# Comparison rows kept in PSUM, sheaf pairs transposed four at once, packed node-wise products, GAT counting without pacing

### What is the reference?

```
# L0: two GAT layers (3 heads of 32, then 1 of 32), then a linear layer
e = leaky_relu(a_s[src] + a_d[dst]); p = exp(e - segment_max(e, dst)[dst])
out = segment_sum(h[src] * p / segment_sum(p, dst)[dst], dst)
# L1: two GCN layers (16 -> 32 -> 16) with batch norm and relu between them
out = segment_sum((x @ W)[src] * dinv[src] * dinv[dst], dst) + b
# L2: sheaf; per edge two reflections from a small network of the pair of ends
h = relu(concat([a, b]) @ W1.T + b1);  v = h @ W2.T + b2      # (a,b) and (b,a)
F = I - 2 v v^T / |v|^2;  out = x - scatter(msg_s, src) - scatter(msg_d, dst)
# L3: tensor product of node and edge features, summed by src
m = silu(einsum('ei,ej,ijh->eh', x[dst], edge_attr, W)) @ W_lin;  agg = segment_sum(m, src)
```

### Which lines change?

- The row `iota` is copied once per stage into a PSUM bank, and the comparisons read it there. In the sheaf and product stages the small 0/1 tile `oh_hi` is written to that bank too, so the wide multiply reads it from PSUM.
- In the sheaf stage four of a group's five pairs are transposed at once (128 columns of SBUF) and the fifth alone. The hidden layer becomes five products of 128 columns, with a copy of the weights for each position, zero elsewhere. The transposes of the next group are issued ahead of the hidden layer of this one, and the vectors have a bank of their own.
- Five of the node-wise products (16- or 32-wide inputs) go through `packed_linear`: eight or four node columns in one transpose, and a block-diagonal weight tile.
- In the GAT stages GpSimd no longer signals every five gathers and VectorE no longer waits for it.

```diff
+def packed_linear(k, name, src, w, out, K, M):
+    pack, most = P // K, 4
+    columns = [(at, min(pack, NT - at)) for at in range(0, NT, pack)]
+    batches = [columns[n:n + most] for n in range(0, len(columns), most)]
...
+                v.memset(wide[:, :, :], 0.0).then_inc(cleared, 1)
...
+                for g in range(pack):
+                    s.dma_start(wide[g * K:(g + 1) * K, g, :], w).then_inc(laid, 16)
...
+                        mm = pe.transpose(pT[n % 2][0:count * K, e * P:(e + 1) * P],
+                                          src[:, at:at + count, :].rearrange("p g f -> p (g f)"), k.ident[:, :])
...
+                        mm = pe.matmul(pO[n % 2][:, e * pack * M:(e * pack + count) * M], tT[n % 2][0:count * K, e, :],
+                                       wide[0:count * K, 0:count, :].rearrange("p g m -> p (g m)"),
+                                       start=True, stop=True)
...
@@ gather_column_loop, histograms, count_in_group, gat_gather
-        if begun and t % GRP == 0:
-            g.sem_inc(begun, 1)
...
+    iota = c.ps(name + "_iota", [P, P])
...
+        v.tensor_copy(iota[:, :], k.iota[:, :]).then_inc(cleared, 1)
...
-            landed(start + first + 1)
...
-                                bc(k.iota[:, :], [P, m, P], 1), ALU.is_equal).then_inc(ready, 1)
+                                bc(iota[:, :], [P, m, P], 1), ALU.is_equal).then_inc(ready, 1)
...
@@ class DirectSums
+            self.oh_hi = [near[:, P + b * NT:P + (b + 1) * NT] for b in range(2)]
...
-        v.tensor_tensor(self.wide[b][:, :, :], bc(self.oh_hi[b][:, :], [P, NT, D], 2),
+        v.tensor_tensor(self.wide[b][:, :, :], bc(self.oh_hi[b], [P, NT, D], 2),
                         M[:, bass.ds(d, 1), 0:D].to_broadcast([P, NT, D]), ALU.mult).then_inc(self.made, 1)
...
@@ sheaf_edges, TensorE
+                        pe.transpose(pT[:, 0:P], pair[:, 0:STACK, :, :].rearrange("p g n d -> p (g n d)"),
+                                     k.ident[:, :])
+                        pe.transpose(pT[0:2 * D, P:2 * P], pair[:, STACK, :, :].rearrange("p n d -> p (n d)"),
+                                     k.ident[:, :]).then_inc(transposed, 1)
...
-                        for h in range(2):
-                            mm = pe.matmul(pH[:, h, 0:HALF], w1[:, :], pairT[:, h, :], start=True, stop=True)
+                            mm = pe.matmul(pH[:, g * P:(g + 1) * P], w1[:, g % STACK, :], pairT[:, g // STACK, :],
+                                           start=True, stop=True)
...
                     def group_step(q, d=None, half=0):
+                        pe.wait_ge(copied, i * NG + q + 1)
+                        transpose(i * NG + q + 1)
                         hidden_layer(i * NG + q)
-                        transpose(i * NG + q + 1)
                         if d is not None:
                             sums.tensor(pe, i - 1, d, half)
-                        pe.wait_ge(copied, i * NG + q + 2)
                         vectors(i * NG + q)
...
@@ callers
-        node_linear(k, "g1a", k.x, wa[:, :, :].rearrange("p s h -> p (s h)"), al, D, 2 * H1)
+        packed_linear(k, "g1a", k.x, wa[:, :, :].rearrange("p s h -> p (s h)"), al, D, 2 * H1)
```

More of the change, by code:

```diff
@@ L228, in _, with transpose, multiply @@
                 multiply(groups - 1, 1)
+def packed_linear(k, name, src, w, out, K, M):
+    pack, most = P // K, 4
+    columns = [(at, min(pack, NT - at)) for at in range(0, NT, pack)]
+    batches = [columns[n:n + most] for n in range(0, len(columns), most)]
+    with ExitStack() as st:
+        c = Ctx(k.nc, st)
+        wide = c.sb(name + "_wide", [P, pack, M])
+        tT = [c.sb(f"{name}_tT{b}", [P, most, P]) for b in range(2)]
+        pT = [c.ps(f"{name}_pT{b}", [P, most * P]) for b in range(2)]
+        pO = [c.ps(f"{name}_pO{b}", [P, 1024]) for b in range(2)]
+        cleared, laid, transposed, copied, product, evacuated = (
+            c.sem(name + s) for s in ("_cleared", "_laid", "_transposed", "_copied", "_product", "_evacuated"))
+        with k.nc.Block() as block:
+            @block.vector
+            def _(v):
+                v.memset(wide[:, :, :], 0.0).then_inc(cleared, 1)
+                for n, batch in enumerate(batches):
+                    first, count = batch[0][0], sum(g for _, g in batch)
+                    v.wait_ge(product, n + 1)
+                    v.tensor_copy(out[:, first:first + count, :],
+                                  pO[n % 2][:, 0:count * M].rearrange("p (g m) -> p g m", m=M)).then_inc(evacuated, 1)
+            @block.sync
+            def _(s):
+                s.wait_ge(cleared, 1)
+                for g in range(pack):
+                    s.dma_start(wide[g * K:(g + 1) * K, g, :], w).then_inc(laid, 16)
+            @block.scalar
+            def _(a):
+                for n, batch in enumerate(batches):
+                    rows_in = batch[-1][1] * K
+                    a.wait_ge(transposed, n + 1)
+                    a.activation(tT[n % 2][0:rows_in, 0:len(batch), :].rearrange("p g q -> p (g q)"),
+                                 pT[n % 2][0:rows_in, 0:len(batch) * P], ACT.Copy).then_inc(copied, 1)
+            @block.tensor
+            def _(pe):
+                def transpose(n):
+                    if n >= 2:
+                        pe.wait_ge(copied, n - 1)
+                    for e, (at, count) in enumerate(batches[n]):
+                        mm = pe.transpose(pT[n % 2][0:count * K, e * P:(e + 1) * P],
+                                          src[:, at:at + count, :].rearrange("p g f -> p (g f)"), k.ident[:, :])
+                    mm.then_inc(transposed, 1)
+                def multiply(n):
+                    pe.wait_ge(copied, n + 1)
+                    if n >= 2:
+                        pe.wait_ge(evacuated, n - 1)
+                    for e, (at, count) in enumerate(batches[n]):
+                        mm = pe.matmul(pO[n % 2][:, e * pack * M:(e * pack + count) * M], tT[n % 2][0:count * K, e, :],
+                                       wide[0:count * K, 0:count, :].rearrange("p g m -> p (g m)"),
+                                       start=True, stop=True)
+                    mm.then_inc(product, 1)
+                transpose(0)
+                pe.wait_ge(laid, 16 * pack)
+                for n in range(1, len(batches)):
+                    transpose(n)
+                    multiply(n - 1)
+                multiply(len(batches) - 1)
@@ L483, in table_view, with gather_column_loop @@
     return k.spread_buf[0:n * F].rearrange("(r f) -> r f", f=F)
-def gather_column_loop(g, i, j, b, table, G, stage, staged, freed, credit, got, count=CH, begun=None):
+def gather_column_loop(g, i, j, b, table, G, stage, staged, freed, credit, got, count=CH):
     g.wait_ge(freed[b], (j + 1) * credit)
@@ L705, in vector_first, with vector @@
         v.memset(oh_lo[0][0][:, 0:2, :], 0.0).then_inc(cleared, 1)
-        v.wait_ge(cleared, 1)
-    def vector(v, ch, i, q, b, landed):
+        v.tensor_copy(iota[:, :], k.iota[:, :]).then_inc(cleared, 1)
+        v.wait_ge(cleared, 2)
+    def vector(v, ch, i, q, b):
         start, n, _ = steps[q]
@@ L755, in __init__, with vector_chunk @@
         self.tensor_first, self.scalar = tensor_first or none, scalar or none
-    def vector_chunk(self, v, ch, i, b, landed):
+    def vector_chunk(self, v, ch, i, b):
         for q in range(self.steps):
-            self.vector(v, ch, i, q, (b * self.steps + q) % 2, landed)
+            self.vector(v, ch, i, q, (b * self.steps + q) % 2)
     def tensor_chunk(self, pe, i, b):
@@ L799, in _ @@
                 over_chunks(g, lambda i, b, j: gather_column_loop(
-                    g, i, j, b, table, G, stage, staged, stored, 32, got, begun=begun))
+                    g, i, j, b, table, G, stage, staged, stored, 32, got))
             @block.vector
@@ L808, in chunk @@
                 def chunk(i, b, j):
-                    side.vector_chunk(v, ch, i, b, lambda n: v.wait_ge(begun, i * NG + n // GRP + 1))
+                    side.vector_chunk(v, ch, i, b)
                     v.wait_ge(stored[b], (j + 1) * 32)
@@ L1088, in count_before_group, with vector_first @@
     r5 = c.sb(name + "_r5", [P, GRP])
-    rowed, hot, hotT, looked, added, copied, ranked = (
-        c.sem(name + s) for s in ("_rowed", "_hot", "_hotT", "_looked", "_added", "_copied", "_ranked"))
+    rowed, hot, hotT, looked, added, copied, ranked, laid = (
+        c.sem(name + s) for s in ("_rowed", "_hot", "_hotT", "_looked", "_added", "_copied", "_ranked", "_laid"))
+    def vector_first(v):
+        v.tensor_copy(iota[:, :], k.iota[:, :]).then_inc(laid, 1)
+        v.wait_ge(laid, 1)
     def vector(v, ch, i, q):
@@ L1138, in scalar @@
             a.activation(table[:, :], pT[:, 0:NT], ACT.Copy).then_inc(copied, 1)
-    return Side(vector, tensor, 3, [(q0, q0 + groups, False)], tensor_first=tensor_first, scalar=scalar,
```

(53 more changed lines are left out.)

31 lines of the change are left out of this document (12 added, 19 removed).

### What does the profiler show before the change?

One profiled execution on the slowest core, in us unless ns is written; L12 is line 12 of the kernel. 1 busy time (PEld: TensorE's weight loads), 2 busy tenths in 40 slices (PEclk: granted clock), 3 DMA queues, 4 the chain that ended last, 5 costly groups with the idle time before them and its releaser, 6 DMA issues. The chain is left out here.

```text
span 39577.9 us, 266258 instructions
## 1 busy us (share of the span) xinstructions
PE 14460.0 (37%) x71326; PEld 10802.8 (27%) x71326; DVE 16055.6 (41%) x34560; ACT 2593.2 (7%) x3901; POOL 22340.3 (56%) x20275
## 2 busy tenths in 40 slices
PE   1111100211111156664666423333443433166664
PEld 1100100110100045553555312222221222044443
DVE  2322327232322556663666413322432323344443
ACT  0000000000000000000000000000100000033331
POOL 5777660455554266664666555555656554467773
PEclk5555555555555577776777756666665666577775
DMA  2000013111111311110111100000000000200001
GB/s 44 14 12 12 14 10 125 15 21 20 21 19 18 117 24 27 28 27 15 30 28 28 22 9 10 10 9 9 12 9 10 11 9 8 50 16 15 15 15 47
DMA packets 1117655, 946.20 MB, mean 24 GB/s; under 512 B 609084, under 2 KB 1060308, under 8 KB 1092308
## 3 DMA queue, kind: packets, MB, share of 16 engines
q1 hardware_dynamic: 468516, 706.27, 6.1%
q0 software_dynamic: 646368, 201.76, 5.3%
q10 hardware_dynamic: 1872, 28.29, 0.2%
HBM read 506.74 MB, written 428.17 MB: 24 GB/s over the span
## 5 line engine op out<-in xcount | busy, mean ns | idle before, releaser
L1152 POOL DMA_INDIRECT messages<-se_M,se_rstage x2625 | 2950.3, 1124 | 4038.1 <-DVE se_M L1533 2950.2
L494 POOL DMA_INDIRECT g1g_G<-tab,g1g_stage x3125 | 3771.3, 1207 | 1756.9 <-issue 1023.6
L494 POOL DMA_INDIRECT g2g_G<-tab,g2g_stage x3125 | 2954.6, 945 | 2575.8 <-DMA maxes<-g2g_S 1303.2
L1152 POOL DMA_INDIRECT messages<-pe_M,pe_rstage x2625 | 3110.0, 1185 | 1165.2 <-issue 791.9
L494 POOL DMA_INDIRECT se_G<-tab,se_stage x3125 | 3008.3, 963 | 1086.3 <-issue 1073.5
L494 POOL DMA_INDIRECT c1c_G<-tab,c1c_stage x2125 | 2642.1, 1243 | 1548.9 <-DMA scan<-c1c_G 763.0
L494 POOL DMA_INDIRECT c2c_G<-tab16b,c2c_stage x2125 | 2626.2, 1236 | 1518.9 <-DMA scan<-c2c_G 669.7
L1478 DVE TENSOR_TENSOR se_V<-se_pTV,s_b 128x160 f32 (+1 forms) x625 | 203.0, 325 | 6709.7 <-remote 3619.0
L1053 DVE SCALAR_TENSOR_TENSOR g2gh_junk<-g2gh_pB,g2gh_src_f,earlier 128x128 f32<-128x128 f32 (+4 forms) x2625 | 1459.2, 614 | 2800.6 <-remote 1821.6
L739 PE MATMUL g1gh_acc<-g1gh_oh_hi,g1gh_oh_lo 128*128 128x100 bf16 x6250 | 772.4, 274 | 4568.2 <-issue 3429.5
L1567 PE MATMUL se_pTV<-ident,se_pair 128*32 128x128 f32 x3125 | 593.2, 336 | 4777.7 <-DVE se_pair L1474 2643.0
(11 more groups left out here) (607 smaller groups left out, 33900.5 us busy)
## 6 DMA issues: line engine op xcount, KB each, us to landing
scans<-g1w_W SPq DMA_DIRECT2D x25, 3187.5 KB, 10.0
c1cm_row<-match SPq DMA_DIRECT2D x500, 128.0 KB
c2cm_row<-match SPq DMA_DIRECT2D x500, 128.0 KB
edges<-g2g_G SPq DMA_DIRECT2D x25, 2062.5 KB, 6.4
g2w_G<-edges SPq DMA_DIRECT2D x25, 2062.5 KB, 11.6
scans<-g2w_W SPq DMA_DIRECT2D x25, 2062.5 KB, 7.3
g1g_G<-tab,g1g_stage POOLq DMA_INDIRECT x3125
g2g_G<-tab,g2g_stage POOLq DMA_INDIRECT x3125
```

Source lines behind the costliest of these rows:

```text
L494: g.indirect_dma_start(out=G[b][:, t, :], out_offset=None, in_=table, in_offset=bass.IndirectOffsetOnAxis(ap=stage[b][:, t:t + 1], axis=0) ...
L1152: g.indirect_dma_start(out=view, in_=M[b][:, DC + t, :], in_offset=None, out_offset=bass.IndirectOffsetOnAxis(ap=stage[b][:, t:t + 1], axis=0)
```

### What were the times without the change?

| | |
|---|---|
| median of three runs | 39368.32 us (38985.96 to 39454.24) |
| the profiled execution | 39579.7 us, span 39577.9 us |
| GpSimd (POOL) busy | 22340.3 us, 56% |
| VectorE (DVE) busy | 16055.6 us, 41% |
| TensorE (PE) busy | 14460.0 us, 37% |
| ScalarE (ACT) busy | 2593.2 us, 7% |
| granted TensorE clock | mean 0.623 of full speed |

### What was predicted before the run?

No stage bound by one engine: GpSimd's indirect DMAs and work beside them take turns; GpSimd sets the product stage's time. 39368 - 75 - 50 - 300 - 220 + 450 = about 39170 us; predicted 39150, 38350 to 39700 in 8 of 10 cases.

### What happened to the run time?

New time over old: 1.1008, so slower.

The changed kernel takes 43218.65 us (median of 10 runs, 43095.23 to 43321.9), the kernel before 39272.51 us beside it: a ratio of 1.1008, 95% interval 1.097 to 1.1045. The profiled execution has a span of 43102.6 us.

A forecast was written before the change was run, and what follows sets the result against it.

The forecast's parts named there:

- The GCN stages gain about 50 us.: GCN stages: they wait for stores too, as the first GAT gather was expected to, so a gain of about 50 us.
- The first GAT gather gives its 818 us back as waiting.: First GAT stage: 818 us of GpSimd stall goes but returns as waiting for stores, leaving 0 to 150 us gain.
- The product stage gains about 300 us.: Product stage: GpSimd sets the time; of 630 us of stall over 2625 scatters, about 300 us go.
- Packed node-wise products gain about 220 us.: Five node-wise products: each costs about 69 us, packed perhaps 25, together a gain of about 220 us.
- The sheaf loses about 450 us by its order.: Sheaf: transposes first leave TensorE standing; 0.9 us on some 20 fast steps in 25 chunks, about 450 us more.
- The strongest counter-case I named, 39800 us: Whole kernel: TensorE's clock falls in the sheaf's new gaps and the unlocked product stage gives nothing, ending about 39800 us.

### Why was the prediction wrong?

**The main cause of the outcome.** The change took away moments in which VectorE stops GpSimd, and in the GCN stages these moments kept TensorE going. While GpSimd issues its indirect DMAs undisturbed, TensorE can fall into a crawl in which its instructions come 1.4 us apart. Before the change about one gather in each GCN group was held up, 499 of 4250 taking 1.6 to 5 us, and TensorE ran 36 matmuls in 10 us in the mean beside GpSimd. After it 85 gathers were held up so, and TensorE ran 15 to 17. Three runs show that the comparisons decide it; how often VectorE stops GpSimd goes with it. With the comparison row of the GCN stages back in SBUF and nothing else undone, the kernel took 40213 us instead of 43219, 3005 of the 3946 us lost. With the row left in PSUM and two useless SBUF-only comparisons added to each group without a gap between them, it took 40468 us. With the same useless work read from PSUM, beside the row in SBUF, it took 40359 us: reading the row in PSUM is harmless there. More VectorE work alone doesn't do it either: with a wait behind each of the useless SBUF-only comparisons GpSimd got in between, 152 gathers took 1.6 to 5 us instead of 731, and the kernel stayed at 43059 us. The second cause is the new order in the sheaf, transposes ahead of the hidden layer: with the comparison row and the small 0/1 tile of the sums back in SBUF, the old order made the sheaf 1243 us shorter.

**"The GCN stages gain about 50 us."** This is the step that failed. The two stages went from 4191 and 4145 us to 5466 and 5169, 2299 us of the 3525 between the spans. I had read GpSimd's stall (1243 ns for a gather against 945) as a cost which, once gone, could at worst turn into waiting. It turned into waiting and took TensorE's fast time with it. The windows of the trace before held the answer. In the first GAT stage 345 of 410 windows of 10 us in which GpSimd gathers have one to six matmuls; in the two GCN stages, where GpSimd is stopped about once in each group, 45 of 626 have. I had asked only how much GpSimd would gain, and not what TensorE does while GpSimd stands.

**"The first GAT gather gives its 818 us back as waiting."** Right for the most part. Its mean fell from 1207 to 945 ns and the wait for stores rose from 515 to 1202 us; the stage went from 5528 to 5339 us, a gain of 189, a little above the 0 to 150 I had put. But the mean hid what the 818 us were: 12 gathers of 61 us each hold about 720 of them, and only the rest is spread. The other gathers of the stage were hardly held up, none of them for over 1.6 us but one of 7.3, and the crawl was there before the change. So there was little for the change to take from TensorE here, and this stage can't tell whether short holds would help. The removed pacing is bounded by the second GAT stage, where it was the only edit: 12 us.

**"The product stage gains about 300 us."** Wrong in sign: it lost 165 us. GpSimd's mean fell as forecast, from 1185 to 996 ns, but its waiting for ScalarE's messages rose from 373 to 1072 us. With the row and the small tile back in SBUF both returned and the stage took 4281 us against 4275. It was not GpSimd that set the time there, but the chain beside it. TensorE was busy for 3225 us instead of 2681 with the same 13,294 matmuls at the same granted clock of 0.77, and for 2679 us with the sums back in SBUF. It isn't the crawl of the GCN stages: windows with at most six matmuls went from 65 of 390 to 2 of 400. That the placement of the sums does it is shown; by what way it lengthens the matmuls is not.

```profile
L1339 PE MATMUL ped_acc<-p_agg,ped_ohl 128*128 128x400 f32 x2000 | 713.5, 500 | 1.4 <-DVE p_agg L1354 1.4
...
L1414 PE MATMUL ped_acc<-p_agg,ped_ohl 128*128 128x400 f32 x2000 | 907.9, 608 | 31.2 <-issue 30.3
```

**"Packed node-wise products gain about 220 us."** Right in kind, and somewhat small: from TensorE's first transpose to its or VectorE's last work each of the five took 68 to 69 us before and 13 to 17 after, about 270 us in all.

**"The sheaf loses about 450 us by its order."** The mechanism was right and what I counted came out, but it was less than half of the loss, 1107 us. I gave 0.9 us to each of some 500 steps outside GpSimd's stretches: the median step went from 5.90 to 6.81 us, and there were about 490. What I left out is what passes while GpSimd issues: 251 of the 625 groups before, 110 after, so that the others had to be done in the pauses. Two causes share it. The sums in PSUM cost 685 us: with them back in SBUF 218 groups lay beside GpSimd's DMAs. The order costs 1243 us: undone as well, it brought 333 groups there and a step of 5.25 us instead of 6.82 outside. The four-at-once transposes seem to pay: with the sums in SBUF and the old order the stage takes 10262 us against 11083 before. (The transposed pairs had a bank of their own there, which may have a part in it.)

**The range.** 38350 to 39700 us with 8% for slower by over 2% assumed that a stall removed can only help or be neutral. The strongest counter-case I named, 39800 us, had a falling clock in it; the granted clock is 0.618 in the mean after and 0.623 before. In the GCN stages it did fall, from 0.76 and 0.77 to 0.68 and 0.69, but TensorE's busy time rose there by 164 and 188 us only, of 1275 and 1024 us lost. The clock was not the main cause.

**What the Trainium skill says of the hold.** The Trainium skill, "SBUF — State Buffer", section "Who interferes with whom", says that a VectorE instruction with two SBUF inputs contends with GpSimd's reads of SBUF; it infers that such a `tensor_tensor` does not hold up descriptor generation. The first half agrees with this trace. The inference does not: a gather beside an unbroken run of such comparisons in the first GAT stage took 61 us and ended with the run, and with one operand in PSUM none there took over 1.2 us. The same section says that "PE and ACT never wait on anyone". No run here shows TensorE wait for a port, so none contradicts it; 4 matmuls in 10 us beside GpSimd's DMAs against 54 in a pause show only that TensorE is slower there, not why.

**What stays open.** The runs show that a hold decides between the two regimes, not what inside the chip slows the instructions. In the changed kernel no packet of an instruction queue begins between 16003.1 and 16111.5 us. The crawl ran from about 16000 to 16095, 5 us longer than GpSimd's last gather, and TensorE was at full rate again from about 16099, some 12 us before the next packet; so it was not simply waiting for such a packet. Whether the hold must have a certain length, or must come at a certain moment in the group, these runs can't tell: the added comparisons change both. Part of the lengthened gathers lies beside other VectorE instructions, and gathers meet comparisons more often when TensorE keeps up, so the counts of held gathers go with the speed but are not a cause by themselves. In the sheaf and the product stage only the placement of the sums was undone; whether it acts by the hold or by what is read from PSUM was not separated there. The new order with more SBUF-only work, and the old order with the sums in PSUM, were not tried.

### What carries over to other kernels?

When one engine stalls another, look at what the rest of the kernel does during the stall before you remove it: here TensorE kept its rate only where GpSimd was stopped now and then. Look at single instructions before you read a mean: 12 gathers of 61 us were most of a stall that looked like 0.26 us on each of 3125. Compare windows, not totals: TensorE's instructions per 10 us with the other engine busy, held up, and idle. And when an instruction is moved ahead of another on an in-order engine, check what filled the wait that now stands bare: the sheaf's hidden layer did.

### What did the runs show of the hardware?

- While GpSimd issues indirect DMAs every 1.25 us (0.94 us and a gap of 0.30), TensorE's instructions can fall to one in 1.4 us without a semaphore wait; in the changed kernel it ran 4 matmuls in 10 us beside the gathers and 54 in a pause, and the crawl ended 5 us after the last gather.
- A VectorE comparison with both inputs in SBUF holds up a GpSimd indirect DMA (2.51 us instead of 0.94 beside two of them, 61 us beside an unbroken run of a hundred); with one input in PSUM it takes VectorE as long (815 against 819 ns for 128x640) and does not.
- A wait of 0.1 us between two such comparisons is enough for GpSimd to get in: the gather of 1.92 us ended 0.82 us after the first of them. Without the two waits in each group the kernel took 40468 us, with them 43059 us.
